# Moving a zero fill and weight loads from ScalarE's queue to the sync engine's, one stage later

### Which function is being tuned?

```
x = LN(x + bitlinear causal attention(x))            # 16 heads of 16          front
x = LN(x + cross attention(x, ctx))                  # masked                  front
x = LN(x + MoE(x): 64 experts, top 6, capacity 48, + shared expert)
x = LN(x + conv attention(x))                        # rope, 16 query heads of 128, window 128
x = LN(x + latent attention(x, ctx))                 # 16 heads, compressed keys
x = LN(x + mixture(x): 16 experts, top 4, no capacity, + shared)
```

```
logits = x @ gate_w.T; scores = sigmoid(logits)
topk_idx = top_k(scores + expert_bias, 4); topk_w = scores[topk_idx] / sum
y = sum over k of topk_w[k] * swiglu_expert[topk_idx[k]](x)
```

### What was edited?

The zero fill leaves `front`: it is issued by the sync engine in conv attention, three transfers of 1152 KB after each store of a block in the looped part (12 of the 16 blocks, 36 in all). The sync engine waits for them at that stage's end. The buffer grows from 304 to 324 blocks of 128 rows. Latent attention's weight loads move from ScalarE to the sync engine, after the first block's projections. The mixture's routing compares with the integer indices without a copy to float, and the mixture instead of the latent stage issues the scatters of the last four blocks (before: two).

```
-CLEAR = 8
-CLEARS = BLOCKS // CLEAR
+CLEAR_ROWS, CLEARS, CLEAR = 12, 3, 9
+BLOCKS = CLEAR_ROWS * CLEARS * CLEAR
...
 # front, sync engine
-            sp.wait_ge(s_cleared, 16 * CLEARS)
...
 # front, ScalarE, "turnC"
-                    for n in range(3 * b, min(3 * b + 3, CLEARS)):
-                        part = to_clear[n * CLEAR * P:(n + 1) * CLEAR * P].rearrange("(c p) n -> p c n", p=P)
-                        act.dma_start(part, zeros[:, :].unsqueeze(1).to_broadcast([P, CLEAR, D])).then_inc(s_cleared, 16)
...
 # conv attention, sync engine
+            blocks = to_clear.rearrange("(r i c p) n -> r i p c n", r=CLEAR_ROWS, i=CLEARS, c=CLEAR)
+
+            def clear(b, i):
+                part = blocks[bass.ds(b, 1), i].rearrange("a p c n -> (a p) c n")
+                sp.dma_start(part, const["zeros"][:, :].unsqueeze(1).to_broadcast([P, CLEAR, D])).then_inc(s_cleared, 16)
...
+                if name == "turn_x" and isinstance(b, int) and b == 1:
+                    sp.wait_ge(projected.sem, projected.at(0, NU))
+                    ahead.start(sp)
...
                 if name == "scale":
                     sp.wait_ge(z_ready.sem, z_ready.at(b, 1))
                     sp.dma_start(row(x_out, b), z[:, par % 2, :]).then_inc(z_stored[par % 2], 16)
+                    if not isinstance(b, int):
+                        for i in range(CLEARS):
+                            clear(b, i)
...
+            sp.wait_ge(s_cleared, 16 * CLEARS * CLEAR_ROWS)
...
 # conv attention, ScalarE
-                if name == "turn_x" and isinstance(b, int) and b == 1:
-                    ahead.start(act)
...
 # latent attention, VectorE, "route"
-                    link(dve.tensor_copy(tidx_f[:, :], tidx[:, :]))
                     link(dve.tensor_tensor(onehot[:, b, :, :],
                                            const["iota"][:, 0:E_MIX].unsqueeze(2).to_broadcast([P, E_MIX, K_MIX]),
-                                           tidx_f[:, 0:K_MIX].unsqueeze(1).to_broadcast([P, E_MIX, K_MIX]), ALU.is_equal))
+                                           tidx[:, 0:K_MIX].unsqueeze(1).to_broadcast([P, E_MIX, K_MIX]), ALU.is_equal))
...
-LATE_SCATTERS = 2
+LATE_SCATTERS = NB - A_ROWS
```

More of the change, by code:

```diff
@@ L252 @@
 E_MIX, K_MIX = 16, 4
-BLOCKS = E_MIX * NB + 48
-CLEAR = 8
-CLEARS = BLOCKS // CLEAR
+CLEAR_ROWS, CLEARS, CLEAR = 12, 3, 9
+BLOCKS = CLEAR_ROWS * CLEARS * CLEAR
+assert BLOCKS >= E_MIX * NB + 48
 F_MOE = 96
@@ L261, in front @@
 def front(nc, sems, const, x_in, wq, wk, wv, wo, ctx_in, wqT, wkT, wvT, bq, bk, bv, cross_mask,
-          gate_w, bias_rows, token_at, slot_of, weight_of, ahead, x_out, to_clear):
+          gate_w, bias_rows, token_at, slot_of, weight_of, ahead, x_out):
     HP = 32
@@ L375, in front @@
         place6 = sb("C_place6", [P, RB, TOPK], BF16)
-        zeros = sb("C_zeros", [P, D])
         spot = sb("C_spot", [P, RB, TOPK, CAP], BF16)
@@ L380, in front @@
         table = sb("C_table", [E_MOE, CAP])
-        s_cleared = sems("ABC_blocks_cleared")
         p_s = [ps(f"A_p_score{r}") for r in range(R)]
@@ L478, in _ @@
             dve.memset(eps[:, :], EPS).then_inc(s_ones, 1)
-            link(dve.memset(zeros[:, :], 0.0))
+            link(dve.memset(const["zeros"][:, :], 0.0))
             link(dve.memset(earlier[:, RB, :], 0.0))
@@ L1223, in conv_attention @@
 def conv_attention(nc, sems, const, x_in, slot_y, slot_of, weight_of, ws_gate, ws_up, ws_down, weights, ahead,
-                   x_out):
+                   x_out, to_clear):
     NH, NKV, HD = 16, 8, P
@@ L1296, in conv_attention @@
         at_ready = ev("rows_at_ready")
+        s_cleared = sems("F_blocks_cleared")
         xin_loaded = [sems(f"F_xin_loaded{n}") for n in range(RING)]
@@ L1766, in latent_attention @@
         tidx = sb("tidx", [P, 8], U32)
-        tidx_f = sb("tidx_f", [P, 8])
         onehot, at_f, first_slot = routing.onehot, routing.at_f, routing.first_slot
@@ L1791, in latent_attention @@
         logits, tanh_ready = ev("logits"), ev("tanh_ready")
-        route_chain, chosen_ready = ev("route_chain", 7), ev("chosen_ready")
+        route_chain, chosen_ready = ev("route_chain", 6), ev("chosen_ready")
         counted, place_chain, places_ready = ev("counted"), ev("place_chain", 3), ev("places_ready")
@@ L2652, in decoder @@
             {n + "_bf": a["c_" + n] for n in ("ident", "ones", "before", "causal4")})
+        const["zeros"] = ctx.enter_context(nc.sbuf_tensor("zeros", [P, D], F32))
         rows = [nc.dram_tensor(f"rows{n}", (NB, P, D), F32, kind="Internal").ap() for n in range(1, 5)]
@@ L2663, in decoder @@
                       a["ctx"], a["L0_xWqT"], a["L0_xWkT"], a["L0_xWvT"], a["L0_xbq"], a["L0_xbk"], a["L0_xbv"],
-                      a["maskT"], a["L0_gate_w"], a["L0_bias_rows"], token_at, slot_of, weight_of, expert_w, rows[0], mix_x)
+                      a["maskT"], a["L0_gate_w"], a["L0_bias_rows"], token_at, slot_of, weight_of, expert_w, rows[0])
                 sems.end_layer()
@@ L2673, in decoder @@
             conv_attention(nc, sems, const, rows[0], slot_y, slot_of, weight_of, a["L0_ws_gate"], a["L0_ws_up"],
-                           a["L0_ws_down"], conv_w, latent_w, rows[2])
+                           a["L0_ws_down"], conv_w, latent_w, rows[2], mix_x)
             sems.end_layer()
```

### What did one profiled run look like?

How to read it: one execution, slowest core, us unless ns; L and a number is a source line. 1 busy time by engine, 2 the same in 40 slices (tenths; PEclk the granted TensorE clock), 3 DMA queues, 4 the chain that set the end, 5 groups by cost and what they waited for, 6 DMA issues and landing times. The chain is left out here.

```text
span 1894.9 us, 32410 instructions
## 1 busy us (share of the span) xinstructions
PE 1545.9 (82%) x9138; PEld 1209.7 (64%) x9138; DVE 1036.2 (55%) x2998; ACT 830.8 (44%) x2724; POOL 642.8 (34%) x740
## 2 busy tenths in 40 slices
PE   2878877776268479999999999968999999779992
PEld 1666656664134368887887888865666666468871
DVE  4333555566554544554455546424777777745485
ACT  2554445453132034444444444425555555345441
POOL 0000000000153544454445544412455554410275
PEclk9876677785598689999999999989999999989996
DMA  3233553440194432111211221010111122045563
GB/s 114 89 127 136 176 171 123 144 151 9 35 278 122 121 75 37 27 26 27 37 27 26 28 35 35 19 41 24 47 60 60 61 62 67 23 143 162 169 198 99
DMA packets 143560, 161.44 MB, mean 85 GB/s; under 512 B 22048, under 2 KB 126272, under 8 KB 143392
## 3 DMA queue, kind: packets, MB, share of 16 engines
q1 hardware_dynamic: 79840, 78.39, 13.9%
q0 software_dynamic: 13824, 36.19, 9.4%
q10 hardware_dynamic: 49728, 44.80, 7.1%
HBM read 89.34 MB, written 69.99 MB: 84 GB/s over the span
## 5 line engine op out<-in xcount | busy, mean ns | idle before, releaser
L1542 POOL TENSOR_TENSOR F_rot<-F_r_cos,F_r_sin 128x512 f32<-128x512 f32 x96 | 123.2, 1288 | 81.0 <-DVE F_r_sin L1638 81.0
L1399 PE MATMUL F_p_proj<-F_high,F_x_high 128*128 128x512 f32 x256 | 115.9, 453 | 19.6 <-ACT F_x_high L1486 11.8
L1456 PE MATMUL F_p_y<-F_wo,F_oT 128*128 128x256 f32 x512 | 121.4, 380 | 0.3 <-ACT F_oT L1515 0.3
L2471 PE MATMUL H_p_gu<-H_w,H_xT 128*128 (+1 forms) x440 | 114.9, 384 | 0.0
L1530 POOL DMA_INDIRECT G_wo<-slot_y,F_rows_at x96 | 93.6, 975 | 43.6 <-issue 26.5
L1509 ACT ACTIVATE F_probs<-F_p_s,F_nmax 128x128 f32<-128x128 f32 x256 | 90.4, 367 | 38.1 <-DVE F_nmax L1643 38.0
L2440 POOL DMA_INDIRECT H_rows<-mix_y,R_at_y x64 | 62.7, 980 | 126.3 <-DMA mix_y<-H_ys 105.4
L1399 PE MATMUL F_p_proj<-F_high,F_x_low 128*128 128x512 f32 x256 | 103.0, 402 | 0.0
L1399 PE MATMUL F_p_proj<-F_low,F_x_high 128*128 128x512 f32 x256 | 102.7, 401 | 0.0
L2028 ACT ACTIVATE G_probs<-G_p_s,G_nmax 128x128 f32<-128x128 f32 x256 | 90.2, 372 | 25.6 <-DVE G_nmax L2166 25.4
L1456 PEld LDWEIGHTS F_p_y<-F_wo,F_oT 128*128 128x128 f32 x512 | 93.8, 191 | 11.4 <-ACT F_oT L1515 0.5
(11 more groups left out here) (387 smaller groups left out, 4218.5 us busy)
## 6 DMA issues: line engine op xcount, KB each, us to landing
mix_x<-C_zeros ACTq DMA_DIRECT2D x38, 1024.0 KB, 8.5
D_w_gu<-L_w_gate_up SPq DMA_DIRECT2D x32, 384.0 KB, 5.2
H_xs<-mix_x SPq DMA_DIRECT2D x94, 128.0 KB, 2.1
mix_y<-H_ys SPq DMA_DIRECT2D x94, 128.0 KB
H_w<-L_w_experts SPq DMA_DIRECT2D x16, 408.0 KB, 3.8
D_w_d<-L_w_down SPq DMA_DIRECT2D x32, 192.0 KB, 6.1
D_raw_weights<-L_w_pack SPq DMA_DIRECT2D x16, 256.0 KB, 5.9
slot_y<-D_ys POOLq DMA_DIRECT2D x32, 96.0 KB, 5.1
```

What stands on the lines that cost most here:

```text
L1399: ins = pe.matmul(p_proj[k % 2][:, :], x[:, t, :], w[:, t, k * U:(k + 1) * U], start=(n == 0), stop=(n == len(halves) - 1))
L1456: ins = pe.matmul(p_y[:, 0:D], oT[:, k % 2, j * P:(j + 1) * P], wo[:, h, :], start=(h == 0), stop=(h == NH - 1))
L1542: pool.tensor_tensor(rot[:, k % 2, :], r_cos[:, k % 2, :], r_sin[:, k % 2, :], ALU.add)\
L2471: ins = pe.matmul(p_gu[i % 2][:, 0:2 * F].rearrange("p (m f) -> p m f", m=2), xT[:, i % 2, t, :], w_gu[:, :, t, bass.ds(expert[i] * F, F)] ...
```

### How fast was the old version?

| what | value |
|---|---|
| median of 3 runs | 1898.89 us |
| profiled execution's own time | 1896.76 us |
| its span | 1894.9 us |
| PE busy | 1545.9 us (82%) |
| DVE busy | 1036.2 us (55%) |
| ACT busy | 830.8 us (44%) |
| POOL busy | 642.8 us (34%) |
| DMA | 161.44 MB, mean 85 GB/s |
| zero fills mix_x<-C_zeros | 38 issues on ScalarE's queue, 1024 KB each, 8.5 us to landing |

### What did the forecast say?

Different engines bind different stages; in the front TensorE is busiest but stops behind ScalarE's fills. 1898.9 - 87 (front) - 13 (weight loads) + 5 (fills in conv attention) - 3 (copy, scatters) = 1801 us, 8 times in 10 between 1768 and 1845.

### What happened to the run time?

Faster: a run takes 5.0% less time than it did.

The changed kernel took 1803.81 us (median of 4 runs, 1800.54 to 1807.52) against 1898.95 us for the kernel before in the same series (1896.95 to 1900.89): a ratio of 0.950, 95% interval 0.9475 to 0.9524. The profiled execution's span is 1804.4 us, 90.5 us less than before.

What follows compares the result with a forecast made beforehand.

Steps and rivals of the forecast that it cites:

- A stop of TensorE of about 4 us in each period goes: Front: three fills on ScalarE ahead of B_q and C_ex make TensorE wait about 4 us for C_ex once a period.
- Behind the stop the clock is at its lower level for some 15 us: Front: after the stop the granted clock is 0.51 for some 15 us; B_wv products take 1.22 against 0.61 us.
- Without fills a block's period takes 20.5 us: Front: period falls from 27.2 to 20.5 us, small VectorE stops included; 6.7 us times 13 periods gives 87 us.
- The weight loads give 13 us: Conv attention: ScalarE's weight loads go, with one 13.0 us stop, 10.8 us of TensorE and half clock behind; about 13 us.
- The fills cost conv attention 5 us: Conv attention: fills share it with gathers and stores, DMA engines about a quarter busy, inputs fetched a row ahead; 5 us given back.
- The feared hold-up by the bursts: Conv attention: 12 rows each wait out a fill burst of some 14 us, about 2000 us; chance of slower 0.03.
- The copy and the late scatters give 3 us: Mixture and latent stage: the dropped copy and eight scatters moved behind the latent stage are worth about 3 us.

### Why was the prediction right?

The forecast was 1801 us, within 1768 to 1845; measured were 1803.8 us. The main cause of the 5% is that in the front three zero fills in a row on ScalarE's queue held ScalarE for some 4 us in each block's period, just ahead of two activations that TensorE needed next, and that TensorE's clock dropped behind each such stop. With only these fills put back there the kernel took 1883.0 us; with the same 36 fills in the same stage on the same queue, but one at a time, 1803.9 us.

- **A stop of TensorE of about 4 us in each period goes.** Right. TensorE's wait for ScalarE at that point fell from 4.0 to 0.31 us, and over the same 1928 matmuls its idle time fell by 32.3 us.
- **Behind the stop the clock is at its lower level for some 15 us, so more is gained than the stop.** Right, and it is the larger half: the granted clock rose from 0.73 to 0.88 (1.2 GHz is 0.5, 2.4 GHz is 1.0) and TensorE's busy time for the same work fell by 50.2 us. The Trainium skill, page "TensorE: Matmul & The Clock Gate", section "HAM oscillation — how this bites in real kernels", tells of a loop in which a wait in each turn brings the array back to half rate each time; the trace of the kernel before agrees, with 0.51 for 15.4 us behind the stop and 1.00 later in the same period.
- **Without fills a block's period takes 20.5 us, between 18 and 23, for small stops by VectorE; 13 periods gain 6.7 us each.** Right on the mean, 20.5 us, but with luck, and the reason given is not the one that shows. The first six periods took 17.7 to 20.0 us at a clock of 0.98, and the nine from 180.6 us on took 20.5 to 24.0 us at 0.83. Of TensorE's 49.8 us of idle time the profile puts 4.8 us down to VectorE and 38.6 us to ScalarE; one stop of 2.3 us, behind which the products took nearly twice their time, came while ScalarE worked on the routing's C_token. Before, the periods averaged 26.0 us and not the 27.2 of the one that was used: the first began at full clock (21.9 us), and the last two had no fills (19.8 and 20.5). So 15 times 5.5 is 82.5 us where 13 times 6.7 gave 87.
- **The weight loads give 13 us.** Right: the first stretch of conv attention went from 85.1 to 72.1 us, and with these loads alone put back on ScalarE it took 85.7 us and the kernel 1819.1 us.
- **The fills cost conv attention 5 us.** Too large: 2.5 us at most from the first to the last block (534.3 to 536.8), and in the kernel with the weight loads put back, which has the same fills there, only 0.3 (534.6). The DMA engines had more room than the quarter busy that the forecast read: a share of 0.18 before, 0.42 after. The feared hold-up by the bursts didn't come: the load of a block of rows behind three fills landed after 9.7 instead of 2.1 us, but no wait of any engine there is put down to a transfer, as blocks are fetched ahead.
- **The copy and the late scatters give 3 us.** Not shown closely: the latent stage got 2.3 us shorter and the mixture 0.8 us longer, so 1.5 net. By the medians, the kernel with only the fills put back was 18.2 us faster than the kernel before, and the weight loads account for 15.3 of that, which leaves 3 for these two parts; single executions scatter by more. They weren't tried by themselves, so which of them it was is open.
- **Missed altogether: the start.** The first group of value products of cross attention began 6.0 us later than before (71.3 against 65.3 us). In the stretch from 48 us to that group, with the same matmuls to within one, the granted clock was 0.52 instead of 0.80. It isn't the fills, whose first came only at 81.6 us in the kernel before: in the kernel with them back on ScalarE that group began at 70.4 us too, and in the traces of all six kernels that share the rest of the change at 70.4 to 73.3 us. Why the clock falls earlier stays open; there is one trace of each kernel. It hid 6 us of gain. The first MoE gave 2.0 us that weren't forecast, which is within what it varies by between traces.

Between the two traces the gain is 90.5 us, against 98 forecast (87 + 13 - 5 + 3): 4.5 us too much in the front's periods, 1.5 in the small parts and the 6.0 us of the start, against 2.5 too much given back and 2.0 found in the MoE. That the misses partly cancel is luck. The medians differ by 95.1 us, nearer to the forecast than the traces; single executions of the changed kernel lay 7 us apart in that series, and those of the kernel before 26 us in a later one, so single traces don't settle terms of 2 or 3 us.

Taking the fills off ScalarE's queue isn't enough by itself. With the same fills at the same place issued by the sync engine the kernel took 1888.3 us, since the next block's load was issued behind them, landed after 10.4 instead of 2.2 us, and stopped VectorE and then TensorE for some 6 us in a period (75.4 us in 12 waits and 77.3 in 13). The change gains because it also moves them to a stage whose loads have slack, not only to another engine.

### What carries over to other kernels?

Look at a transfer's issue as an instruction on its engine: find what stands behind it in that engine's order and who waits for that, and count the half-clock stretch behind TensorE's stop as well as the stop. Take the stretch from a trace: in the front TensorE was idle for 92.3 us and busy for 302.28 with the fills on ScalarE, but idle for 116.1 and busy for only 276.55 with them on the sync engine. Large fills don't have to leave a busy stage: one at a time, between other work of the engine, 36 fills of 1152 KB cost nothing here, where three in a row cost 79 us. Small loads issued behind bulk transfers can land late (10.4 against 2.2 us here), so check how far ahead those are issued. Small stops are worth a look too: after the change, the last nine periods of the front still ran at a clock of 0.83.

### What did the runs show of the hardware that I had not expected?

- The time to issue a transfer isn't fixed. One of 1152 KB took 0.38 us when the one before it had been issued 2.7 us or more earlier, and up to 4.22 us as the third in a row, in both cases on ScalarE's queue. In the kernel before, the DMA engines were busy throughout such a stop (a share of 1.03 from 193.8 to 197.6 us); that the issue waits for them isn't shown. On the sync engine's queue one issue in a row of three took up to 3.9 us. The Trainium skill, page "Perfetto Trace Analysis", section "Summary: the profiler window per engine type", says that for such a transfer the profile reports the wait for the descriptor generator and its work, not the movement of the data; the rows here agree, as an issue of 0.38 us stood for a transfer that landed 6.4 us later (median).
- The Trainium skill, page "DMA: Bandwidth & Descriptors", section "Issuing engines are not separate DMA queues", says that issuing from several engines saves only the time on the sequencer, "which is usually small relative to the DMA itself". Here a row of three issues took 3.9 to 5.6 us in a block's period, against a landing of 9.3 us (median), and breaking up the rows on the same queue was worth 79 us.
- A load of 128 KB that was issued behind three fills on the same queue landed after 10.4 us. In the kernel before, where it was issued some 2 us ahead of each three fills on the other queue, it landed after 2.2 us (medians of 16 loads). A load issued on the other queue behind the fills was not measured.
- The front ran no slower at 182 GB/s than at 43 GB/s: 306.2 against 307.2 us for the same 1928 matmuls.
